# A pre-norm decoder layer on one core: the last stage's softmax shift goes to VectorE, the feed-forward normalisation goes behind the projection, and the orders of the last stage are new

### What is the reference?

```
x = x + SelfAttention(layernorm(x))            # softmax over 1024 keys
x = x + CrossAttention(layernorm(x), context)  # softmax over 64 keys
h = gelu(layernorm(x) @ ternary(W_fc).T)       # exact gelu, 256 -> 1024
x = x + layernorm(h, ln_w, ln_b) @ ternary(W_proj).T   # 1024 -> 256
```

### What was edited?

Five things are changed, all in the last stage or at its door.

1. **Softmax shift.** A new DVE step `score_less` writes scores minus maximum into `pe_` (128x512, one instruction), and frees the PSUM bank. `c_exp` becomes one exponential of 512 columns from `pe_` to `pe_`. (`NARROW` is empty, so every tile takes this way.)
2. **Normalisation behind the projection.** `f_stats`, `f_apply` and `xhat` are gone. `gelu` writes into a tile of four blocks and also gives its row sum (`accum_out`). POOL makes minus the mean over 32 (`means_f`), ACT makes the variance by a Square over 1024 columns with a sum (`squares`), PE transposes the gelu output itself, and DVE ends with two new steps of four instructions each: `f_centre` adds mean times `w_sum`, `f_out` multiplies by the reciprocal root and adds `x2_f`. `w_sum` is the product of `ln_w` and the ternary weights, made once by a new `prepare(4)` after step 0; DVE makes its operand (`lb` from `ln_w`) in step 0.
3. **Orders.** The order of PE, ACT, DVE, POOL and of the PSUM ring is new in the loop and behind it. `o2(c)` moves from the end of step c to the start of step c+1, and the first transpose of a chunk goes to the end of the step before.
4. **Attention tail.** `t_split` of `w_p` moves from before `kbd` to between the two halves of `x1`. SP loads `x_in` for chunk 0 one wait earlier; POOL runs `x_plus_b(0)` first, and `normalise(1)` waits for `xn2_ready`, which `x1_apply` sets.
5. **Waits.** `fc` for blk 1 and the last chunk's `f_proj` wait for `f_centred` in place of `out_added`; `gelu` waits for all transposes of the chunk before.

The diff, cut to its core:

```
-                act.wait_ge(nmx_done, 8 * c + i + 1)
-                if c:
-                    act.wait_ge(pt_done, 8 * (c - 1) + i + 1)
-                r = BANK["s", c, i]
-                for h in range(8):
-                    a = act.activation(pe_[:, i, h * CTX:(h + 1) * CTX], ps[:, r, h * CTX:(h + 1) * CTX], ACT.Exp,
-                                       bias=nmx[:, i, h:h + 1])
-                a.then_inc(exp2_done, 1)
...
+                else:
+                    act.wait_ge(less_done, less_count(c, i))
+                    act.activation(pe_[:, i, :], pe_[:, i, :], ACT.Exp).then_inc(exp2_done, 1)
...
+            def score_less(c, i):
+
+                if not 0 <= c < NCH or narrow(c, i):
+                    return
+                dve.wait_ge(nmx_done, 8 * c + i + 1)
+                if c:
+                    dve.wait_ge(pt_done, 8 * (c - 1) + i + 1)
+                dve.tensor_tensor(pe_[:, i, :].rearrange("p (h t) -> p h t", h=8),
+                                  ps[:, BANK["s", c, i], :].rearrange("p (h t) -> p h t", h=8),
+                                  nmx[:, i, :, None].broadcast_to([P, 8, CTX]), ALU.add).then_inc(less_done, 1)
...
+                if c == 1:
+                    pool.wait_ge(xn2_ready, 1)
                 pool.tensor_tensor(onT[:], on_raw[:], r_raw[:], ALU.mult).then_inc(o_normed, 1)
...
+                pool.wait_ge(gelu_done, BLK * c + blk + 1)
+                if c >= 2:
+                    pool.wait_ge(f_centred, c - 1)
+                pool.tensor_tensor(nmean[:, c % 2, blk:blk + 1], gsum[:, blk:blk + 1], mean_of[:], ALU.mult).then_inc(means_ready, 1)
...
-                               ACT.Gelu).then_inc(gelu_done, 1)
+                               ACT.Gelu, accum_out=gsum[:, blk:blk + 1]).then_inc(gelu_done, 1)
...
+                act.wait_ge(means_ready, n + 1)
+                if n:
+                    act.wait_ge(squares_done, n)
+                if c:
+                    act.wait_ge(frstd_ready, n - BLK + 1)
+                act.activation(squared[:], gl_tile(c, blk), ACT.Square, scale=1.0 / ROOT, bias=nmean[:, c % 2, blk:blk + 1],
+                               accum_out=gvar[:, blk:blk + 1]).then_inc(squares_done, 1)
...
+                for blk in range(BLK):
+                    i = dve.scalar_tensor_tensor(out=xo[:, blk, :], in0=w_sum[:], scalar=nmean[:, c % 2, blk:blk + 1],
+                                                 in1=ps[:, 6 + blk // 2, (blk % 2) * E:(blk % 2 + 1) * E],
+                                                 op0=ALU.mult, op1=ALU.add)
+                i.then_inc(f_centred, 1)
...
+                dve.wait_ge(f_centred, c + 1)
+                dve.wait_ge(frstd_ready, BLK * (c + 1))
+                dve.wait_ge(x2_kept, c + 1)
+                for blk in range(BLK):
+                    i = dve.scalar_tensor_tensor(out=xo[:, blk, :], in0=xo[:, blk, :], scalar=frstd[:, c % 2, blk:blk + 1],
+                                                 in1=x2_f[:, c % 2, blk, :], op0=ALU.mult, op1=ALU.add)
+                i.then_inc(out_added, 2)
...
-                    pe.wait_ge(xhat_done, BLK * (c + 1))
-                    pe.wait_ge(gelu_done, BLK * c + 3)
+                    pe.wait_ge(gelu_done, BLK * (c + 1))
```

More of the change, by code:

```diff
@@ L34 @@
 WARM_UP = 22
+ROOT = 32
 BLK = CH // P
@@ L74, with narrow, less_count @@
 BANK.update(TAIL)
+def narrow(c, i):
+    return c == 0 and i in NARROW
+def less_count(c, i):
+    return 8 * c + i + 1 - sum(1 for k in NARROW if c > 0 or k <= i)
 BEFORE = {tile: RING[n - 4] for n, tile in enumerate(RING) if n >= 4}
@@ L608, in _ @@
                     pool.wait_ge(pv_done, GROUPS * UNITS)
[L609 to L613, removed]
                 probabilities(c, 2)
+                means_f(c - 2, 3)
                 probabilities(c, 3)
                 rstd_2(c + 1)
+                rstd_f(c - 2, 1)
+                rstd_f(c - 2, 2)
                 probabilities(c, 4)
+                rstd_f(c - 2, 3)
+                x2_plus_b(c - 1)
                 probabilities(c, 5)
@@ L620, in _ @@
                 probabilities(c, 7)
-                rstd_f(c - 1, 0)
[L622 to L629, removed]
+                means_f(c - 1, 0)
+                normalise(c + 2)
+                if c + 2 > 0:
+                    x_plus_b(c + 2)
+                probabilities(c + 1, 0)
+                means_f(c - 1, 1)
+                means_f(c - 1, 2)
+                probabilities(c + 1, 1)
+                rstd_f(c - 1, 0)
+                x1_plus_b(c + 1)
+                rstd_3(c)
+            means_f(END - 1, 3)
+            rstd_f(END - 1, 1)
+            rstd_f(END - 1, 2)
+            rstd_f(END - 1, 3)
+            means_f(END, 0)
+            means_f(END, 1)
+            means_f(END, 2)
+            means_f(END, 3)
             x2_plus_b(END)
-            for blk in range(BLK):
-                rstd_f(END, blk)
+            rstd_f(END, 0)
+            rstd_f(END, 1)
+            rstd_f(END, 2)
+            rstd_f(END, 3)
         @block.scalar
@@ L869, in _ @@
             ft_high(END - 1, 5)
+            squares(END - 1, 2)
+            squares(END - 1, 3)
             gelu(END, 0)
@@ L875, in _ @@
             gelu(END, 3)
-            for t in range(HT):
-                ft_high(END, t)
+            ft_high(END, 0)
+            ft_high(END, 1)
+            ft_high(END, 2)
+            ft_high(END, 3)
+            squares(END, 0)
+            ft_high(END, 4)
+            squares(END, 1)
+            ft_high(END, 5)
+            squares(END, 2)
+            ft_high(END, 6)
+            squares(END, 3)
+            ft_high(END, 7)
         @block.vector
@@ L1089, in _ @@
             n += 1
-            for k in range(2):
-                x1_half(0, k)
+            x1_half(0, 0)
+            t_split(1, w_p, t_p)
+            x1_half(0, 1)
             x1_stats(0)
@@ L1701, in _ @@
+            o2(END, 0)
+            o2(END, 1)
             f_transpose(END - 1, 1)
-            for t in range(3):
-                f_transpose(END - 1, t + 2)
-                f_proj(END - 1, t)
+            f_transpose(END - 1, 2)
+            f_proj(END - 1, 0)
+            f_transpose(END - 1, 3)
+            f_proj(END - 1, 1)
+            f_transpose(END - 1, 4)
+            f_proj(END - 1, 2)
             t3(END, 0)
@@ L1714, in _ @@
             fc(END, 3)
-            for t in range(4, HT):
-                f_proj(END - 1, t)
-            for t in range(4):
-                f_transpose(END, t)
-            for t in range(4):
-                f_proj(END, t)
-                f_transpose(END, t + 4)
-            for t in range(4, HT):
-                f_proj(END, t)
+            f_proj(END - 1, 5)
+            f_proj(END - 1, 6)
+            f_proj(END - 1, 7)
+            f_transpose(END, 0)
+            f_transpose(END, 1)
+            f_transpose(END, 2)
+            f_transpose(END, 3)
+            f_proj(END, 0)
+            f_transpose(END, 4)
+            f_proj(END, 1)
+            f_transpose(END, 5)
+            f_proj(END, 2)
+            f_transpose(END, 6)
+            f_proj(END, 3)
+            f_transpose(END, 7)
+            f_proj(END, 4)
+            f_proj(END, 5)
+            f_proj(END, 6)
+            f_proj(END, 7)
 def kernel(x, ctx_1024, L0_attn_W_qkv, L0_attn_b_qkv, L0_attn_W_out, L0_attn_b_out,
```

334 lines of the change are left out of this document (183 added, 151 removed), and 6 rows, old and new, of the table RING_PHASE.

### What does the profiler show before the change?

The page is one execution under the profiler, slowest core; times in us unless marked ns, Lnnn a source line. Parts: engine busy times, 40 slices in busy tenths (PEclk is TensorE's granted clock), DMA queues, the critical chain, the costliest instruction groups (busy, mean ns, idle before and its releaser), DMA issues.

```text
span 1180.8 us, 19363 instructions
## 1 busy us (share of the span) xinstructions
PE 1131.4 (96%) x6648; PEld 592.4 (50%) x6648; DVE 1019.7 (86%) x1909; ACT 885.5 (75%) x1958; POOL 299.6 (25%) x436
## 2 busy tenths in 40 slices
PE   8999999999999999999999999998789999999987
PEld 6544333333333333333333333343568778768767
DVE  5678899999999999999999999974588988988766
ACT  5312688878888888888888888865798889889853
POOL 2124010110110111011011000013665645645431
PEclk9999999999999999999999999998999999999999
DMA  5867122660430331233144000031211111100001
GB/s 180 270 207 233 72 38 33 146 120 11 65 60 7 65 60 32 39 60 51 21 64 65 9 11 8 15 105 50 74 35 40 55 56 35 55 19 19 2 19 36
DMA packets 45921, 75.00 MB, mean 64 GB/s; under 512 B 10112, under 2 KB 23808, under 8 KB 45824
## 3 DMA queue, kind: packets, MB, share of 16 engines
q0 software_dynamic: 9648, 27.27, 13.2%
q1 hardware_dynamic: 36176, 46.50, 13.1%
HBM read 47.53 MB, written 25.69 MB: 62 GB/s over the span
## 4 chain that ended last, share of the span: by engine, by line
PE 75%; DVE 11%; ACT 8%; issue 2%; POOL 2%; DMA 1%; SPq 1%; POOLq 0%; DVEq 0%; ACTq 0%
PE ps L1455 21%; PE ps L1442 21%; PE ps L1289 12%; PE ps L1328 11%; PE ps L1641 4%; DVE xhat L1182 3%; PE ps L1626 2%; DVE fstats L1169 2%; ACT pe_ L744 2%; PE ps L1558 2%; ACT ot L732 1%; ACT prob L669 1%; PE ps L1570 1%; ACT xn L772 1%; DVE maxes L927 1%
## 5 line engine op out<-in xcount | busy, mean ns | idle before, releaser
L934 DVE TENSOR_REDUCE maxes<-ps 128x1 f32<-128x512 f32 x968 | 607.0, 684 | 30.6 <-PE ps L1328 14.2
L669 ACT ACTIVATE prob<-ps 128x512 f32<-128x512 f32 x1024 | 531.6, 604 | 118.4 <-PE ps L1442 117.0
L1442 PE MATMUL ps<-Qs,Ks 50*128 50x512 f32 x1024 | 377.5, 452 | 3.8 <-ACT prob L669 1.4
L1328 PE MATMUL ps<-Ks,Qs 48*128 48x512 f32 x1024 | 320.9, 430 | 3.0 <-DVE maxes L927 2.6
L1442 PEld LDWEIGHTS ps<-Qs,Ks 50*128 50x128 f32 x1024 | 168.2, 185 | 309.4 <-ACT prob L669 297.5
L1455 PE MATMUL ps<-prob,V_all 128*32 128x512 f32 x2048 | 273.6, 606 | 0.0
L1328 PEld LDWEIGHTS ps<-Ks,Qs 48*128 48x128 f32 x1024 | 166.4, 186 | 49.9 <-DVE maxes L927 16.7
L358 POOL DMA_DIRECT2D Qs<-qk_scratch x90 | 44.4, 500 | 465.8 <-PE ps L1455 465.6
L744 ACT ACTIVATE pe_<-ps,nmx 128x64 f32<-128x64 f32 x512 | 109.5, 397 | 20.7 <-DVE nmx L1112 20.6
L582 POOL TENSOR_TENSOR pe_<-pe_,rsum 128x512 f32<-128x512 f32 x64 | 66.0, 1043 | 58.7 <-DVE rsum L1129 58.7
L656 ACT ACTIVATE parts<-ps,b_qk 128x512 fp32r<-128x512 f32 x32 | 22.0, 687 | 68.2 <-PE ps L1289 68.2
(11 more groups left out here) (127 smaller groups left out, 1246.6 us busy)
## 6 DMA issues: line engine op xcount, KB each, us to landing
qk_scratch<-parts SPq DMA_DIRECT2D x32, 512.0 KB, 5.2
Qs<-qk_scratch POOLq DMA_DIRECT2D x90, 128.0 KB, 5.2
Ks<-qk_scratch POOLq DMA_DIRECT2D x90, 128.0 KB, 7.5
o_scratch<-ot SPq DMA_DIRECT2D x128, 32.0 KB
on_raw<-o_scratch SPq DMA_DIRECT2D x8, 512.0 KB
r_raw<-r_scratch SPq DMA_DIRECT2D x16, 256.0 KB
x_in<-in_x SPq DMA_DIRECT2D x8, 512.0 KB, 5.3
out<-xo SPq DMA_DIRECT2D x8, 512.0 KB, 2.9
```

The costliest lines, as they stand in the source:

```text
L669: act.activation(prob[:, U % 2, j // 2, j % 2, :], ps[:, ST_BANK[n], :], ACT.Exp).then_inc(exp_done, 1)
L934: dve.tensor_reduce(maxes[:, qc, j * BLK + blk, half:half + 1], ps[:, MAX_BANK["tile", t], :], AX.X, ALU.max).then_inc(max_reduced, 1)
L1328: pe.matmul(ps[:, bank, :], stack(Qs[g], j, STACK, slice(q0, q0 + P)), stack(Ks[g], j, STACK, slice(half * 512, (half + 1) * 512)), start= ...
L1442: pe.matmul(ps[:, ST_BANK[n], :], stack(Ks[g], j, ROWS, slice(kb * P, (kb + 1) * P)), stack(Qs[g], j, ROWS, slice(qc * CH, (qc + 1) * CH)) ...
```

### How fast was the old version?

| | |
|---|---|
| median of three runs | 1179.52 us (1178.5 to 1180.77) |
| the profiled execution's own time | 1182.6 us |
| its span, first to last instruction | 1180.8 us |
| PE busy | 1131.4 us (96%) |
| DVE busy | 1019.7 us (86%) |
| ACT busy | 885.5 us (75%) |
| POOL busy | 299.6 us (25%) |
| mean granted clock of TensorE | 0.991 |

### Faster or slower?

Change in run time: -1.2%.

The changed kernel takes 1166.16 us (median of 4 runs, 1164.59 to 1169.54) where the kernel before took 1180.14 beside it (4 runs, 1178.5 to 1184.12): a ratio of 0.988, interval 0.9855 to 0.9905. That is 14 us less, where 21 were forecast; 1166 is inside the range and outside the forecast's own 1153 to 1163. The profiled execution has a span of 1167.6 us and its own time 1169.54, so 13.2 us of span and 13.1 of time less than the one before.

A forecast was written before the change was run, and what follows sets the result against it. PE was taken as the bound, 41.2 us for a full step without waits. A -7.9, B -3.6, C -6.1, D -5.1, E +1.6 sum to -21.1, from 1179.5 to 1158 us; own range 1153 to 1163, of all 1149 to 1169.

The forecast's parts named there:

- A: Attention tail: vbd and x1_apply no longer collide with POOL's onT and x_b, hole and slow clock go; -7.9 us.
- C: Full steps 2 to 5: PE without waits, 41.2 us a step for 42.7; -6.1 us.
- E: Last write: f_centre and f_out take eight DVE instructions, 2.9 us for 1.3; +1.6 us, bounds +0.9 and +2.1.
- B: Steps 0 and 1: +2.0 us with new PE work in step 0, -5.6 in step 1; -3.6, bounds +2 and -9.
- D: Step 7 and the end: fewer PE waits, less slow clock, 71.7 us for 76.8; -5.1 us.
- the count of 5.9 us: Within A: PE's pieces from t2 to the first scores at full clock, with the waits for copies, 5.9 us.
- all idle kept: Upper bound of B: PE's idle time in steps 0 and 1 stays; +2 us.
- PE stalls anyway: Rival: full steps lose their up to 1.5 us again through thin margins and B halves; 1166 us, chance 0.22.
- the collision of `xhat` and `onT`: Full steps, one part of C: DVE's xhat took 2.85 us beside POOL's onT and 0.76 alone.
- the 1.4 us of Squares: Within D, last stretch: ACT's ft_high and Squares make it 12.3 us where PE alone would need 10.9; +1.4.
- the 1.7 left for a slow clock: Within D: 1.7 us kept for a slow PE clock behind the waits after the loop, half of what there was.
- Table loads: Rival: Square between exponentials needs ACT table loads, 7.7 us a step, steps of 45 us; 1181 us, chance 0.07.

The follow-up runs named there:

- e1: The kernel before with only the attention tail's POOL and SP part of the change, t_split left in place: 1175.15 us, ratio 0.9940.
- e5: The changed kernel with prepare(4) moved from the end of step 0 into PE's hole ahead of t2(1, 0): 1161.50 us, ratio 0.9832.
- e11: The changed kernel with each Square run twice on ACT up to chunk 5: 1168.12 us, ratio 0.9887 to the kernel before.
- e3: The kernel before with POOL's normalise and x_plus_b moved ahead of the normalisation's roots from step 1 on: 1174.71 us, ratio 0.9928.
- e7: The changed kernel with chunk 6's f_out moved behind the last chunk's low halves on DVE: 1163.51 us, ratio 0.9841.
- e8: The changed kernel with three of the last chunk's Squares placed earlier, between and behind its gelus on ACT: 1166.12 us, ratio 0.9864.
- e9: The changed kernel with the edits of e5 and e7 together: 1159.61 us, ratio 0.9819 to the kernel before.
- e10: The kernel before with the edits of e1 and e3 together, all else as before: 1166.23 us, ratio 0.9881.
- e2: The changed kernel without POOL's wait of normalise(1) for xn2_ready: 1169.10 us, ratio 0.9887 to the kernel before.

### Why was the prediction right, and where it was off?

Faster was right. The mechanism was right in A, C and E; in B a clock that fell was left out, and in D the cause named was not the one at work. The sum was 8 us too optimistic: 3.6 of them are B, 1.7 D, 1.5 A, and 1.1 C and E.

- **A** (-6.4 for -7.9). Both collisions went as costed. 0.7 is that PE's values ended later, which differs by more than that from one execution to the next; 0.6 is a wait for an exponential of self-attention that the count of 5.9 us had left out. e1 confirms the price: -6.9 alone.
- **B, the term that was mis-sized** (0.0 for -3.6). Step 0 was to be +3.6 - 1.6 = +2.0 and measured +4.4. Its idle time fell from 6.5 to 5.2 us, much as forecast: the chain of `x1` kept its 21 us, so a hole stayed. What the sum had at nothing is the slow clock behind the hole, 2.0 us in this execution (`t2` and `q2` at 1.97 and 2.80 where 1.04 and 1.88 stand in e5). That the new PE work stands behind the hole and doesn't fill it was seen, but not what it costs: the same work in the hole gives -5.2 (e5), 3.2 for the hole and 2.0 for the clock. The bound of +2 for "all idle kept" was too low as well, since the new work alone is +3.6. Step 1 was 1.2 short of its forecast, with PE idle for 2.3 of its 33.3 us where half a microsecond was assumed.
- **C** (-5.5 for -6.1). The promise of at most 1.5 us a step was right, and the schedule closed: PE without a wait, ACT at 33.2 as computed, DVE at 33.8 for 30.5 (`f_centre` and `f_out` 4.1 for 2.8 among others). e11 and the flat steps reject the rival *PE stalls anyway*: 1166 was its number, but by other places, and that the time agrees with it is chance. The forecast named the collision of `xhat` and `onT` as one part of C. e3 shows it was enough for all of it, with the chain of gelu, `fstats` and `xhat` left in.
- **D** (-3.4 for -5.1), a sum of errors both ways. The last stretch took 15.5 for 12.3: the 1.4 us of Squares were not there (e5, e7, e8) and PE's own work was 11.6 and not 10.9 (e9), but DVE's `f_centre` and `f_out`, costed as time on DVE and not as something that the last low halves queue behind, made a hole of 2.4, and the slow clock behind it cost 1.5 (82.3 here, 80.8 in e5 with the same hole). Before that stretch it went better than forecast: PE waited 3.3 us for the 4.4 assumed, and the 1.7 left for a slow clock were not needed (the mean clock from 1118.55 to 1145.33 is 1.00).
- **E** (+2.1 for +1.6). 0.42 us an instruction and not 0.36, the upper bound.
- **Table loads** (0.07) did not come. Square between exponentials has no load.

Left open: what the rewrite of softmax and normalisation could give with POOL's instructions placed as in e3 in the changed kernel; why PE's full step is 0.3 us longer in the new order, busy throughout in both; and why the end is 1.7 us longer in e3 and e10. None of these was tried.

### What carries over to other kernels?

Before rewriting a stage for its average loads, look for the one instruction with two durations (`xhat`, 0.76 and 2.85): here moving its neighbour on another engine gave as much as the whole rewrite of the loop (e10). New work for the bounding engine belongs in a hole that it already has, and a chain that keeps its length keeps its hole. Where a queue has an instruction that nobody waits for ahead of one that the bounding engine waits for, the sum of busy times does not show it; the order does.

### What did the runs show of the hardware?

The same hole of 3.4 us ahead of `t2(1, 0)` was followed by the lower of the two clock levels (1.2 for 2.4 GHz) in some executions and not in others. Behind it `q2` took 2.80 us in the changed kernel, 3.07 in e8, 3.05 in e11 and 2.22 in e2, and 1.88 in e7 (row above), with PE's instructions before it the same. At the end, the hole of 2.37 us left a piece at 2.06 in the changed kernel and in e8, and 1.21 in e5. Which it will be, I find nothing in PE's rows before the hole to tell; a forecast had better hold both, 1.5 to 2 us apart here. Shorter waits are no safe side either: behind the wait of 1.5 us for chunk 7's `t3` the clock stayed up in the changed kernel, in e5 and in e9, and fell in e7.

A row sum of ACT costs a separate ACTIVATION_READ_ACCUMULATOR of 0.20 us behind the instruction itself, with gelu as with Square.
